# Two attention stages of a one-core kernel, written out without the engines' loops

## The diff under test

In both stages `over` calls the body for every strip or window, on every engine. Every number in it is then a constant of the program; the bodies themselves, their instructions for the data, their waits and their order are as before.

```diff
@@ block_stage @@
     def over(eng, body):
 
-        for first in range(-1, 3):
-            body(first, first // 2, first % 2)
-        pairs = (NSTRIP - 5) // 2
-        with eng.Fori(0, pairs) as i:
-            body(i * 2 + 3, i + 1, 1)
-            body(i * 2 + 4, i + 2, 0)
-        for s in range(3 + 2 * pairs, NSTRIP + 1):
+        for s in range(-1, NSTRIP + 1):
             body(s, s // 2, s % 2)
@@ grid_stage @@
     def over(eng, body):
 
-        body(-1, -1, 1)
-        body(0, 0, 0)
-        pairs = (NWIN - 3) // 2
-        if pairs > 0:
-            with eng.Fori(0, pairs) as i:
-                body(i * 2 + 1, i, 1)
-                body(i * 2 + 2, i + 1, 0)
-        for w in range(1 + 2 * pairs, NWIN + 1):
+        for w in range(-1, NWIN + 1):
             body(w, w // 2, w % 2)
```

## What the kernel has to compute

```python
def tblock(x, rel_table, rel_idx, qkv_w, proj_w, proj_b, ln_g, ln_b, fc1_w, fc1_b, fc2_w, fc2_b):
    net = mha(x, qkv_w, proj_w, proj_b, rel_table, rel_idx) + x   # 4 heads of 32, softmax(q k^T * s + bias) v
    net = layernorm(net, ln_g, ln_b)
    shortcut = net
    net = net @ fc1_w.T + fc1_b
    net = net @ fc2_w.T + fc2_b
    return net + shortcut

# x: (1, 128, 224, 224) f32
net = window_partition(_gn(x), 7, 7)                 # 1024 windows of 49 tokens
net = tblock(net.reshape(nb, h * w, ch), b_rel_table, idx_b, ...)
net = unbind_win(...)
net = window_partition(net, 32, 32)                  # 49 windows of 1024 tokens
net = tblock(net.reshape(nb, h * w, ch), g_rel_table, idx_g, ...)
out = x + unbind_win(...)
```

## Where the time went without the edit

| | before |
|---|---|
| time, median of 3 runs | 5424.05 us (5421.19 to 5424.82) |
| time of the profiled execution | 5421.97 us, span 5420.4 us |
| matrix engine busy | 4967.3 us (92%), mean granted clock 0.957 |
| vector engine busy | 4202.2 us (78%) |
| scalar engine busy | 4050.1 us (75%) |
| GpSimd busy | 1011.3 us (19%) |
| instructions in the record | 131044 |
| fetches of instructions, two queues | 464 packets, 7.60 MB; 295 packets, 2.42 MB |
| matrix engine idle, `s_ps` L542 for "issue" | 32.5 us, 12 times |
| matrix engine idle, `m_ps` L556 for "issue" | 31.3 us, 12 times |

### Profiler output for the unedited kernel

How to read it: one execution, slowest core, us unless ns; L and a number is a source line. 1 busy time by engine, 2 the same in 40 slices (tenths; PEclk the granted TensorE clock), 3 DMA queues, 4 the chain that set the end, 5 groups by cost and what they waited for, 6 DMA issues and landing times. The chain is left out here.

```text
span 5420.4 us, 131044 instructions
## 1 busy us (share of the span) xinstructions
PE 4967.3 (92%) x46382; PEld 3115.6 (57%) x46382; DVE 4202.2 (78%) x6648; ACT 4050.1 (75%) x6972; POOL 1011.3 (19%) x575
## 2 busy tenths in 40 slices
PE   2899999997999999999999999999999999999963
PEld 1666666664655555655555555555565555565642
DVE  5777777775887887888888888888888888888843
ACT  0666666675887787888788887887787778888864
POOL 1455555550111111110110110110111011011100
PEclk6999999998999999999999999999999999999987
DMA  6555555551111111111111111111111111111148
GB/s 222 144 145 145 145 144 144 143 130 51 46 35 41 47 35 41 46 35 41 46 35 41 46 40 39 43 41 39 42 44 39 39 42 39 41 48 35 36 203 373
DMA packets 213799, 423.94 MB, mean 78 GB/s; under 512 B 58800, under 2 KB 126896, under 8 KB 210352
## 3 DMA queue, kind: packets, MB, share of 16 engines
q1 hardware_dynamic: 195632, 359.84, 24.0%
q10 hardware_dynamic: 16400, 28.38, 1.4%
q0 software_dynamic: 1008, 25.69, 1.1%
HBM read 131.14 MB, written 77.07 MB: 38 GB/s over the span
## 5 line engine op out<-in xcount | busy, mean ns | idle before, releaser
L1133 DVE CUSTOM_DVE_ANT_0 g_score<-g_s_ps,gbias 128x1024 f32<-128x1024 f32 x1568 | 1920.4, 1225 | 568.3 <-PE g_s_ps L983 468.1
L1086 ACT ACTIVATE g_probs<-g_score,row_min 128x1024 f32<-128x1024 f32 x1568 | 1799.2, 1147 | 262.7 <-DVE row_min L1133 254.0
L967 PEld LDWEIGHTS g_t_ps<-ident,g_probs 128*128 128x128 f32 x12544 | 1470.6, 142 | 521.3 <-issue 383.8
L967 PE MATMUL g_t_ps<-ident,g_probs 128*128 128x128 f32 x12544 | 1649.3, 275 | 1.7 <-ACT g_probs_t L1077 0.9
L1145 DVE COPY g_probs_t<-g_t_ps 128x512 f32<-128x512 f32 x1568 | 1075.5, 686 | 128.2 <-PE g_t_ps L967 128.1
L1077 ACT ACTIVATE g_probs_t<-g_t_ps 128x512 f32<-128x512 f32 x1568 | 931.9, 594 | 310.8 <-PE g_t_ps L967 298.1
L983 PE MATMUL g_s_ps<-g_kstack,g_qstack 128*128 128x512 f16 x3136 | 964.1, 388 | 106.7 <-issue 96.3
L1008 PE MATMUL g_o_ps<-g_probs_t,g_vals 128*32 128x256 f32 x12544 | 1009.8, 394 | 4.9
L983 PEld LDWEIGHTS g_s_ps<-g_kstack,g_qstack 128*128 128x128 f16 x3136 | 179.2, 97 | 705.5 <-issue 589.6
L1170 POOL TENSOR_SCALAR inv_wide<-g_row_inv 128x512 f32<-128x512 f32 x98 | 146.5, 1495 | 1883.3 <-DVE g_row_inv L1155 1883.3
L1008 PEld LDWEIGHTS g_o_ps<-g_probs_t,g_vals 128*32 128x32 f32 x12544 | 249.8, 108 | 274.5 <-issue 272.6
(11 more groups left out here) (139 smaller groups left out, 5699.7 us busy)
## 6 DMA issues: line engine op xcount, KB each, us to landing
stack<-parts SPq DMA_DIRECT2D x1024, 98.0 KB
chunk<-in_x SPq DMA_DIRECT2D x49, 512.0 KB, 8.3
strip<-in_x SPq DMA_DIRECT2D x32, 784.0 KB, 5.9
net<-done_strip SPq DMA_DIRECT2D x32, 784.0 KB, 3.8
tokens<-net SPq DMA_DIRECT2D x49, 512.0 KB, 4.0
g_kstack<-g_kh SPq DMA_DIRECT2D x392, 64.0 KB, 2.0
g_kstack<-g_kl SPq DMA_DIRECT2D x392, 64.0 KB, 2.0
g_qstack<-g_qh SPq DMA_DIRECT2D x392, 64.0 KB, 2.0
```

The lines of the kernel that those rows point to most:

```text
L967: mm = t.transpose(t_ps[:, k, m * P:(m + 1) * P], probs[:, b, at:at + P], c["ident"][:, :])
L1086: a.activation(probs[:, b, :], score[:, b, :], ACT.Exp, bias=row_min[:, b:b + 1], scale=-1.0, accum_out=row_sum[:, p, s:s + 1]).then_inc(e ...
L1133: v_.tensor_tensor_reduce(score[:, b, :], s_ps[:, b, :], c["gbias"][:, h, at:at + GW, :].rearrange("p r c -> p (r c)"), 1.0, 3.0e38, ALU.a ...
```

## Forecast, written ahead of the run

The prediction took the matrix engine to set the pace; 131 us (grid stage) and 90 us (block stage), together 221 us, off 5424 us gave 5203 us. It forecast 5206 us, range 5185 to 5240 us.

## On the chip

The kernel now needs 4.3% less time.

| | before | after |
|---|---|---|
| time, median | 5422.62 us (5414.86 to 5424.82, 4 runs) | 5187.35 us (5184.18 to 5189.2, 4 runs) |
| ratio after to before | | 0.9568, 95% interval 0.9551 to 0.9585 |
| time of the profiled execution, span | 5421.97 us, 5420.4 us | 5184.18 us, 5182.6 us |
| setup, to the first `s_ps` matmul | 151.6 us | 151.2 us |
| block stage, to the first `g_m_ps` transpose | 1084.8 us | 992.3 us |

The kernel became 235 us faster by the medians and 237.8 us by the spans: 92.5 us in the block stage, 145.8 us in the grid stage, nothing elsewhere. By these marks the block stage of the kernel before runs from 151.6 to 1236.4 us, and so begins earlier than the 270 us given ahead. The page of the kernel after: the two engine and clock lines, and the two queues that bring instructions (packets, MB, share).

A forecast was written before the change was run, and what follows sets the result against it.

The forecast's parts named there:

- The two terms of the sum, 131 and 90 us: Predicted savings from removing loop turns: 22 of 5.96 us in the grid stage, 12 of 7.51 us in the block stage.
- The idle of the bottleneck lies wholly on the path that sets the end: Grid stage: the matrix engine's 96.3 us idle in 44 waits for "issue" all lies on the path setting the end.
- A turn costs more than its idle time, as the clock falls behind it: Grid stage: each turn loses 5.96 us, about 4.1 us idle, the rest matmuls at a lower granted clock; 131 us.
- the same two steps: Grid stage, matrix engine: claimed to take 13.62 us across a jump and 7.66 us across a written-out window boundary.
- The block stage, 12 turns of 7.51 us, 90 us: Block stage: two units take 22.58 us across a jump, should take 15.07 us; 7.51 us lost 12 times, 90 us.
- Nothing for fetching longer code: Both stages: no time added for fetching, since long loop bodies and straight code behind the loop already run undisturbed.
- The strongest way to the other side: Longer instruction streams refilled late, at about a turn's price: time stays 5424 us or reaches 5435 us; same 0.03, slower 0.03.
- Perhaps 10 us lost again to the restacking transfers of the block stage: Block stage: with the turns gone, restacking transfers have less slack, which may eat perhaps 10 us in all.
- The registers that the waits were computed in: Both stages: removed along with the jumps; no term of the predicted saving was given to them.

## Afterwards

### Why the prediction was right

The prediction was 5206 us (5185 to 5240 us); the time is 5187.35 us. It lies in the range, but only 2 us above its lower end. The two terms of the sum, 131 and 90 us, were together 17 us smaller than what the stages lost, and the forecast stood another 3 us above the sum.

**The main cause.** The matrix engine, which is busy nearly all the time, stood still at each backward jump of its own loop, because the first instructions of the round, about 1800 or 2500 matmuls and weight loads back, had to be fetched again, and then worked at half its clock for a while. There were 34 such turns, 22 in the grid stage and 12 in the block stage. The number that shows it: with the matrix engine's program alone written out the kernel took 5213.29 us against 5416.82 us before, and with every engine but this one written out it took 5414.6 us. That it is the distance and not the jump shows in the written-out kernel with 34 jumps to near code put in: 5189.47 us, and not one packet of instructions more.

**The idle of the bottleneck lies wholly on the path that sets the end: right.** The 160 us that it waited for "issue" in both stages (96.3 + 32.5 + 31.3 us) are gone, and the span went down by more than that.

**A turn costs more than its idle time, as the clock falls behind it: right in kind, too small in size for the grid stage.** The prediction measured one turn, the first, at 5.96 us, and took it 22 times, 131 us. (What it called "the same two steps" are three, across the turn and at the undisturbed boundary alike, so the difference stands.) Measured in the same way the 22 turns cost 5.6 to 7.8 us, 6.58 us on average and 144.7 us together, and the stage lost 145.8 us. This is the step that was off, by 15 us: the first is one of 15 cheaper turns, of 5.6 to 6.8 us, and seven cost 7.2 to 7.8 us. Behind the first turn the granted clock was 0.60 and 0.54 in two slices of 2 us; behind the second it was 0.50 in three slices and 0.83 in a fourth, and four steps across that turn took 18.28 us (1653.65 to 1671.93 us) where four across the first took 16.46 us (1492.69 to 1509.15 us). Of the 6.58 us, 4.38 us are idle (96.3 / 22), and the other 2.2 us are work at the lower clock: at the second turn the matmuls behind it took 3.0 us longer than elsewhere, beside 4.7 us of idle.

**The block stage, 12 turns of 7.51 us, 90 us: right.** The stage lost 92.5 us, 7.7 us per turn.

**Nothing for fetching longer code: right but for 2.6 us.** The written-out program is several times longer (85 bodies against 17), and its matrix engine is busy for 2998 of 3000 us in the grid stage. In the steady part of the block stage it waits twice for "issue", 1.8 and 0.8 us; whether for a late fetch is not shown. It fetches less than the loops did: 373 + 186 packets of instructions against 464 + 295. The strongest way to the other side, late fetches at the price of the turns, did not happen. The Trainium skill, "Runtime: NRT & Kernel Launch", section "Instruction fetch mechanics", states this: fetching ahead is sequential, and a taken branch to a target outside the window that is held forces a fetch before execution goes on. The traces agree, with two gaps of about 2.2 us per turn on the matrix engine in the grid stage, 3 packets of its instructions in 16 us around one turn against one in about 15 us in straight code, and with 34 jumps to near code that cost 2 us together by the medians and fetched nothing.

**Perhaps 10 us lost again to the restacking transfers of the block stage: wrong, there was next to none.** The matrix engine's waits for them (the copies from `parts` to `stack`) are 16.6 us after and 16.4 us before, although the DMA engines' busy share rose from 0.56 to 0.63 in the steady part.

**The registers that the waits were computed in: counted as worth nothing, and they were worth little.** With rounds of 22 windows and 12 strips, where the registers stay and only two turns are left, the kernel took 5194.89 us. With the registers kept on the other engines alone, a window without a turn took 77.49 us against 77.41 us, which is some 4 us in the grid stage.

### What to carry to other kernels

A loop of an engine with a long body costs a price at each turn, and it is paid in full only on the engine that sets the pace: here 6.6 us on average in one stage and 7.7 us in the other on the matrix engine, and at most 1.5 us in the grid stage for those of the other engines once that one had none. Longer rounds give nearly all of the gain of a written-out program (two turns in place of 34: 5194.89 us against 5187.35 us), so it is enough to make the number of turns small. To price it ahead, look for idle time put down to "issue" on the bottleneck, compare the distance of the same two instructions across a turn and across a boundary without one, and average that over several turns, since one alone was about 10% too small.

### What the runs showed of the hardware

- The two instruction queues belong to different engines. The first went from 464 to 373 packets whenever the matrix engine was written out, and stayed at 464 when all the others were (373 with it alone; 383 with two of its turns left); the second went from 295 to 186 when the others were. A packet of the first is about 16 KB (7.60 MB in 464), one of the second about 8 KB (2.42 MB in 295). Not all of the 91 packets are code fetched again, as the loops of the matrix engine also have 2062 more instructions to run. At 249 matmuls and weight loads per packet (92764 in 373) these are 8 packets, which leaves about 83, or 2.4 per turn, as an estimate. The 109 packets of the second queue are not divided in this way; 8652 instructions fewer account for a part of them.
- A turn on the matrix engine showed two gaps, 2.2 us each on average in the grid stage (96.3 us in 44) and 2.7 us in the block stage (63.8 us in 24), with a single matmul (grid stage) or the 32 of a unit (block stage) between them. With one turn alone left in the grid stage, it showed a single gap, of 2.0 us. The scalar engine's turn showed one as well, of 2.0 us (44.2 us in 22, in the grid stage of the kernel whose matrix engine alone was written out).
- A stop of the matrix engine (4.1 us of idle at the first turn, 4.7 us at the second) was followed by work at a granted clock of 0.50 for some 3 us in one case and over 6 us in the next, at the same place of the program. In the kernel with one turn left, a single stop of 2.0 us was followed by 0.50 in the next slice of 2 us and 0.65 in the one behind it. With the stops gone the granted clock was 1.00 for 3000 us of the grid stage.
